# Histogram columns of a graph layer: four compares of VectorE against one, with an interleaved moving operand

**Profile.** One profiled execution on the slowest core, in us unless ns is written; L12 is line 12 of the kernel. 1 busy time (PEld: TensorE's weight loads), 2 busy tenths in 40 slices (PEclk: granted clock), 3 DMA queues, 4 the chain that ended last, 5 costly groups with the idle time before them and its releaser, 6 DMA issues.

```text
span 1914.3 us, 31796 instructions
## 1 busy us (share of the span) xinstructions
PE 1650.3 (86%) x7477; PEld 1060.6 (55%) x7477; DVE 1487.4 (78%) x4839; ACT 843.9 (44%) x2294; POOL 1344.3 (70%) x1381
## 2 busy tenths in 40 slices
PE   6999999689899999988877787877688888888886
PEld 3556555456566665644454454454465666656564
DVE  8999977477678777547888888888577777777776
ACT  2422567255455555545565565654122222322222
POOL 0077777677777777747777777777577777777774
PEclk9999999699999999999999999999678887887888
DMA  6322211456556555543333333333111111111111
GB/s 206 133 89 89 83 51 45 142 148 166 155 154 161 155 158 160 157 130 105 104 106 105 106 107 106 105 106 105 54 31 37 35 34 34 36 34 34 34 34 27
DMA packets 102667, 184.98 MB, mean 97 GB/s; under 512 B 33458, under 2 KB 45212, under 8 KB 102492
## 3 DMA queue, kind: packets, MB, share of 16 engines
q0 software_dynamic: 56480, 117.16, 24.2%
q1 hardware_dynamic: 46012, 65.80, 9.7%
HBM read 126.06 MB, written 56.79 MB: 96 GB/s over the span
## 4 chain that ended last, share of the span: by engine, by line
POOL 33%; issue 12%; DMA 7%; PE 6%; DVE 2%; DVEq 0%; ACT 0%; POOLq 0%; SPq 0%; ACTq 0%
POOL arena L463 18%; POOL arena L451 15%; DMA arena<-y_rows,dst_idx 5%; PE bank L607 3%; DMA arena<-attention_rows,src_idx 1%; PE bank L496 1%; PE bank L711 1%; DVE acc L1218 1%; PE turn L513 0%; PE turn L515 0%; PE turn L496 0%; DVE xb L1218 0%; PE bank L719 0%; DVEq L325 0%; DVE arena L1369 0%
## 5 line engine op out<-in xcount | busy, mean ns | idle before, releaser
L451 POOL DMA_INDIRECT arena<-y_rows,dst_idx x782 | 756.7, 968 | 266.7 <-issue 210.2
L607 PE MATMUL bank<-arena,hot 128*128 x1664 | 477.4, 409 | 135.4 <-DMA arena<-y_rows,dst_idx 88.5
L463 POOL DMA_INDIRECT arena<-attention_rows,src_idx x416 | 400.1, 962 | 138.2 <-issue 124.0
L607 PEld LDWEIGHTS bank<-arena,hot 128*128 128x128 f32 x1664 | 291.7, 194 | 315.7 <-issue 288.3
L1218 DVE TENSOR_TENSOR acc<-bank,acc 128x256 f32 (+1 forms) x832 | 351.6, 423 | 100.0 <-PE bank L607 69.2
L711 PE MATMUL bank<-arena,hot 128*128 128x260 f32 x832 | 326.9, 524 | 75.1 <-DVE acc L1218 74.4
L496 PE MATMUL bank<-arena,hT 128*128 128x512 f32 x700 | 333.3, 607 | 0.1
L439 POOL DMA_INDIRECT slots<-arena x176 | 185.6, 1054 | 145.2 <-DVE arena L1073 89.1
L711 PEld LDWEIGHTS bank<-arena,hot 128*128 128x128 f32 x832 | 183.3, 249 | 180.4 <-ACT hot L844 83.3
L1218 DVE TENSOR_TENSOR xb<-bank,xb 128x256 f32 x416 | 173.1, 416 | 60.1 <-PE bank L607 56.3
L513 PE MATMUL turn<-arena 128*128 128x416 f16 (+1 forms) x608 | 205.4, 338 | 3.8 <-ACT arena L736 3.8
(11 more groups left out here) (236 smaller groups left out, 1987.0 us busy)
## 6 DMA issues: line engine op xcount, KB each, us to landing
y_rows<-arena SPq DMA_DIRECT2D x200, 256.0 KB, 2.4
arena<-y_rows,dst_idx POOLq DMA_INDIRECT x782, 2.9
arena<-attention_rows,src_idx POOLq DMA_INDIRECT x416, 2.4
arena<-in_L_gnn_W SPq DMA_DIRECT2D x16, 256.0 KB, 4.3
out<-arena SPq DMA_DIRECT2D x24, 128.0 KB
slots<-arena POOLq DMA_INDIRECT x176
xb<-in_x SPq DMA_DIRECT2D x1, 1280.0 KB, 6.6
xb<-in_x SPq DMA_DIRECT2D x1, 1152.0 KB
```

The costliest lines, as they stand in the source:

```text
L451: pool.indirect_dma_start(out=ring_rows[layer][:, c % RING, :], out_offset=None, in_=y_dram[layer], in_offset=bass.IndirectOffsetOnAxis(ap ...
L463: pool.indirect_dma_start(out=arows[:, s, :], out_offset=None, in_=tab_dram, in_offset=bass.IndirectOffsetOnAxis(ap=by_src.idx[:, c:c + 1] ...
L607: last = pe.matmul(sum_ps[p % 3][:, v * D:(v + 1) * D], hot[:, ring_slot(g, 2 * h + v), :], ring_rows[layer][:, bass.ds(places[2 * h + v], ...
```

**Timings so far.**

| | before |
|---|---|
| time, median of 3 | 1918.2 us (1917.42 to 1918.48) |
| profiled execution | 1916.08 us, span 1914.3 us |
| TensorE busy | 1650.3 us, 86% |
| VectorE busy | 1487.4 us, 78% |
| ScalarE busy | 843.9 us, 44% |
| GpSimd busy | 1344.3 us, 70% |
| mean granted TensorE clock | 0.923 |
| four compares of a block (L1185) | 392 instructions, 105.9 to 211.7 us |
| products of the histogram (L504) | 392 instructions, 107.2 to 212.4 us |

**Task.**

```python
def _rgcn_conv(x, W, Wroot, b, src, dst, etype):     # R = 8 relations, called twice
    xs = x[src]
    seg = dst * R + etype
    sums = segment_sum(xs, seg, num_segments=N * R)
    cnt = segment_sum(ones_like(xs[:, 0]), seg, num_segments=N * R)
    mean = sums / maximum(cnt, 1.0)[:, None]
    return x @ Wroot + b + einsum('nrd,rde->ne', mean.reshape(N, R, -1), W)
```

**Change tried.** The entry list is written as f16 instead of f32. A second table, `iota_h`, holds 0 to 199, each four times, made once by GpSimd. The moving one-hots of a block are laid out with the four edges interleaved, and one `tensor_tensor` over 128 x 800 elements replaces four `tensor_scalar` over 128 x 200. Each product then reads its 200 moving columns at a stride of four f16 elements (8 bytes) instead of contiguously.

```diff
+        tile_rel16 = tile_rel[:, 0:CHUNKS // 2].bitcast(F16)
...
+        wide4 = (cols[0:EP, 0:8 * CHUNKS].bitcast(F16).rearrange("p (b x) -> p b x", b=4)[:, :, 0:4 * HC]
+                 .rearrange("p b (e u) -> p b e u", u=4))
+        iota_at = 6 * CHUNKS + 2 * HC
+        iota_h = cols[:, iota_at:iota_at + 2 * HC].bitcast(F16).rearrange("p (e u) -> p e u", u=4)
...
+            pool.iota(iota_h[:, :, :], [[1, HC], [0, 4]], base=0, channel_multiplier=0,
+                      allow_small_or_imprecise_dtypes=True).then_inc(pool_const, 1)
...
-                    last = pe.matmul(hist_ps[:, 0:HC], lanes[:, b, :, u], wide[:, 4 * b + u, 0:HC],
+                    last = pe.matmul(hist_ps[:, 0:HC], lanes[:, b, :, u], wide4[:, b, :, u],
                                      start=False, stop=False, skip_group_check=True)
...
-                    link(dve.scalar_tensor_tensor(out=tile_rel[:, real], in0=tile_f[:, real], scalar=float(R),
+                    link(dve.scalar_tensor_tensor(out=tile_rel16[:, real], in0=tile_f[:, real], scalar=float(R),
                                                   in1=et_i[:, :], op0=ALU.mult, op1=ALU.add))
...
-            dve.wait_ge(pool_const, 3)
+            dve.wait_ge(pool_const, 4)
...
                 dve.tensor_tensor(lanes[:, b, :, :], iota4[0:EP, :, :], four(low16, c4), ALU.is_equal)
-                for u in range(4):
-                    c = 4 * c4 + u
-                    last = dve.tensor_scalar(wide[:, 4 * b + u, 0:HC], iota16[0:EP, 0:HC], tile_rel[:, c:c + 1], None,
-                                             ALU.is_equal)
-                last.then_inc(hist_ready, 1)
+                entries = tile_rel16[:, 4 * c4:4 * c4 + 4].unsqueeze(1).broadcast_to([EP, HC, 4])
+                dve.tensor_tensor(wide4[:, b, :, :], iota_h[:, :, :], entries, ALU.is_equal).then_inc(hist_ready, 1)
```

More of the change, by code:

```diff
@@ L257, in build_gnn @@
         wide = cols[0:EP, 0:8 * CHUNKS].bitcast(F16).rearrange("p (s c) -> p s c", c=CHUNKS)
+        wide4 = (cols[0:EP, 0:8 * CHUNKS].bitcast(F16).rearrange("p (b x) -> p b x", b=4)[:, :, 0:4 * HC]
+                 .rearrange("p b (e u) -> p b e u", u=4))
+        iota_at = 6 * CHUNKS + 2 * HC
+        iota_h = cols[:, iota_at:iota_at + 2 * HC].bitcast(F16).rearrange("p (e u) -> p e u", u=4)
+        assert TILES * CHUNKS // 4 <= iota_at and iota_at + 2 * HC <= 8 * CHUNKS
         lanes, lanes_hi, lanes_lo = (cols[0:EP, 8 * (CHUNKS + k * P):8 * (CHUNKS + (k + 1) * P)].bitcast(F16)
```

**Estimate beforehand.** It took TensorE, busy nearly all the histogram stage, and then the first gather's wait for permutation and scatters as the bound. Sum: 1918.2 - 0.9 (earlier TensorE end) - 1.3 (faster scatters) = 1916.0 us, range 1911.5 to 1919.5.

**Effect.**

| | before | after |
|---|---|---|
| median | 1918.34 us (1917.42 to 1919.88, 4 runs) | 1955.53 us (1955.05 to 1958.69, 4 runs) |
| profiled execution, span | 1914.3 us | 1953.6 us |
| first and last histogram product | 107.2 and 212.2 us | 108.3 and 249.6 us |
| last of the 176 scatters issued | 332.42 us | 332.86 us |
| first gather of the first layer | 340.49 us | 377.96 us |

A forecast was written before the change was run, and what follows sets the result against it.

The forecast's parts named there:

- rival: Histogram products: TensorE reads a stride-four moving operand at half pace, adding 34 us, about 1947 us in all; slower had 0.16.
- The slack of 5 us: Histogram stage: TensorE's waits for VectorE's columns, 4.4 us at weight loads, taken off the 34 us of slower products.
- VectorE's gain: Histogram stage: one operation for four compares saves 0.23 us in each of 98 blocks, 23 us, little on the path.
- The 0.9 us: First gather: TensorE ending 5 us earlier gains only about 0.9 us, as the scatters' reload arrives barely 0.9 us before use.
- The 1 to 2 us from faster scatters: GpSimd's scatters, paced at 1.34 us each while VectorE is full: a fifth less VectorE work may shorten that by 1 to 2 us.
- That part of the chain: Behind the histogram stage: the first layer's gather wants both TensorE's permutation and the scattered slots; last scatter issued at 332.42 us.

**Why the prediction was wrong.**

**The main cause, which the prediction held for the unlikely case.** It forecast 1916.0 us and gave 0.16 to slower; the kernel took 1955.5 us. Its sum has no term for TensorE: it took a moving operand read at a stride of four f16 elements (8 bytes) as costing nothing, because no row showed one, and kept the cost as a rival. That is the step that failed. It does cost: a product of 200 columns takes 0.179 us instead of 0.086 us, at the full clock (granted 1.00, the level of 2.4 GHz, from 130 to 213 us in both kernels). 392 products x 0.093 us = 36.5 us, and the kernel became 37 us slower. With the strided read put alone into the old kernel, all of VectorE's work as before, it took 1961.4 us against 1921.4 us; with the read alone made contiguous in the new kernel it took 1927.0 us. The prediction priced its rival, a strided read at half the pace, nearly right: 34 us, or 1947 us with 5 us of slack taken off. (Its working is loose: twelve products in 1.19 us are 0.099 us each, and 392 x 0.09 us is 35 us; by their starts they are 0.086 us, which gives the 34.) Its chance was too small: a form of access that no row has shown deserved nearer one half than one sixth, and a range that reaches it.

**The slack of 5 us, which was not there.** The rival was reduced by TensorE's waits for VectorE. They were 4.4 us at its weight loads before and 5.0 us after. Before, 1.8 us of them lie at the first two blocks, where TensorE arrives before VectorE has made any columns in advance; the other 2.6 us are eleven gaps of 0.24 us between weight loads, while the products of the load before still ran: TensorE's products filled 104.86 of the stage's 105.00 us, and 141.28 of 141.30 us after. So nothing was absorbed, and the full 36.5 us showed.

**VectorE's gain, right in size and worth nothing.** The single operation was forecast to shorten a block of four edges by 0.23 us; it did by 0.24 us (0.82 against 1.06 us). VectorE was not what the stage waited for: it spent the 23 us, and more, waiting for TensorE to free one of the four blocks of the ring (55.4 us). The 0.9 us that an earlier end of TensorE was to gain did not come either: even with the read made contiguous the permutation was read at 339.09 us (338.20 us before), with a histogram that began 1.0 us later.

**The 1 to 2 us from faster scatters, which did not come.** The prediction reasoned that GpSimd's indirect transfers are slowed by VectorE's being busy, so less VectorE work would speed them up. In the kernel as changed the chain of 176 scatters took 240.6 us from first to last, as before. The kind of operation and VectorE's pauses count too. With the stride taken out and the single operation kept, the chain grew to 247.5 us, and the kernel took 1927.0 us against 1921.4 us, 0.26% slower (0.14% to 0.37%). The largest part in the trace is one scatter of 5.60 us beside a tensor_tensor run of 5.0 us without a break (4.6 us of the 6.9), where the old order of one tensor_tensor and four tensor_scalar had let every scatter of the stage through in at most 1.33 us. With the stride in both kernels, the single operation again made the chain longer: 240.6 us against 232.4 us with the four compares. Two runs that add one operation of 128 x 200 elements per block to the single operation with the contiguous read tell the kind apart from the amount: 1941.6 us and a chain of 261.6 us with a tensor_scalar, 1954.1 us and 270.6 us with a tensor_tensor. More work made the chain 14 us longer, its kind 9 us more; so more work of VectorE does slow the scatters, as the prediction reasoned, and what it left out is the kind. The Trainium skill, SBUF — State Buffer, section "Who interferes with whom", states that a VectorE instruction with two SBUF inputs contends with a GpSimd instruction that reads SBUF; the trace agrees for this scatter (5.60 us against 0.98 us), while two others, in the run with a further tensor_tensor per block, took 1.02 us beside such a stretch. The kernel as changed has a scatter of 5.59 us at the same place, yet its chain is none the longer. VectorE waited 55.4 us for ring space there, and 20.9 us with the read made contiguous; that these waits gave GpSimd its time back fits, but no run changes them alone. And a longer chain would have been hidden, as the permutation came 43 us behind the last scatter.

**What stood.** The first gather waits for the permutation and the scatters, and what follows it shifts as a whole: 1573.8 us before and 1575.6 us after from the first gather to the end. That part of the chain was read rightly, and it is why both effects, of TensorE and of GpSimd, reach the end nearly at full size (with the read made contiguous the first gather started 6.6 us later and the kernel took 5.6 us more).

Open: what lets one scatter through beside tensor_tensor operations in 1.02 us and holds another for 5.60 us, how few and how long the gaps are that GpSimd needs, and how much of the 5.6 us varies from run to run, since each scatter chain comes from one trace, and on other chips than the kernel before's.

**What to carry to other kernels.**

Before interleaving operands to merge VectorE operations, ask how the next reader's pace depends on the distance between elements: f16 at a stride of two (4 bytes) nearly kept TensorE's pace for the moving operand (0.091 against 0.086 us), a stride of four halved it. Where TensorE is the engine that a stage waits for, time given back by VectorE is worth nothing, and time added to TensorE is paid in full. And where GpSimd issues indirect transfers beside VectorE, look at VectorE's pauses and its unbroken runs of tensor_tensor as well as at how much it has to do: one operation for four took VectorE less time and made the chain of scatters 7 us longer.

**What the hardware showed beyond expectation.**

- A product of 200 f16 columns took 0.086, 0.091, 0.179 and 0.355 us at strides of 1, 2, 4 and 8 elements. Up to 4 bytes between elements was nearly free; from there the time doubled with each doubling of the distance. The granted clock was 1.00 for each. The Trainium skill, SBUF — State Buffer, section "Door 1: The DMA port swizzle", has it that one can stride for free up to 8 bf16 elements, within lines of 16 bytes; for the moving operand of a product these runs show otherwise, and they decide: a stride of four f16 elements, two reads in each 16 bytes, took 0.179 us, twice the 0.086 us of the contiguous read with eight.
- The stationary operand of the same products was read at a stride of four in all kernels, and its load took 0.11 us, next to the 0.10 us of the contiguous f16 load of the zero table (128x128 both). The price that these runs show fell on the moving operand.
- With the same VectorE time per block (1.00 us) the longest scatter was 1.71 us or 7.31 us, by the kind of the added operation. Scatters of 0.96 us grew to 5.60, 6.30 and 7.31 us beside unbroken tensor_tensor runs, but others took 1.02 us there.
